# Patch embedding from fp16 pairs with 128 contraction rows, image loads behind the row stores

**Profile.** How to read it: one execution, slowest core, us unless ns; L and a number is a source line. 1 busy time by engine, 2 the same in 40 slices (tenths; PEclk the granted TensorE clock), 3 DMA queues, 4 the chain that set the end, 5 groups by cost and what they waited for, 6 DMA issues and landing times.

```text
span 3991.8 us, 113926 instructions
## 1 busy us (share of the span) xinstructions
PE 3544.0 (89%) x34868; PEld 3031.0 (76%) x34868; DVE 2963.2 (74%) x10928; ACT 2710.0 (68%) x8224; POOL 2224.6 (56%) x4063
## 2 busy tenths in 40 slices
PE   2289999999999999999999999999979999999994
PEld 1188888888888888888888888889856666666663
DVE  6879989898888888888888889889944444444431
ACT  1188888788788788788788778788735545555552
POOL 0046656555556556556556556556646656566664
PEclk9999999999999999999999999999989999999997
DMA  7871211211211211211111211111023333333335
GB/s 231 274 240 35 51 35 37 49 35 36 49 35 39 46 35 36 49 35 41 45 35 38 47 35 43 42 35 39 11 49 60 62 59 60 58 63 60 59 55 122
DMA packets 209003, 245.98 MB, mean 62 GB/s; under 512 B 37897, under 2 KB 188346, under 8 KB 204666
## 3 DMA queue, kind: packets, MB, share of 16 engines
q1 hardware_dynamic: 155258, 195.48, 18.1%
q0 software_dynamic: 53248, 43.84, 7.8%
HBM read 161.21 MB, written 87.61 MB: 62 GB/s over the span
## 4 chain that ended last, share of the span: by engine, by line
PE 35%; DVE 28%; issue 19%; POOL 11%; ACT 3%; SPq 1%; DVEq 1%; DMA 1%; POOLq 1%; ACTq 0%
PE banks L626 7%; POOL SUM L1347 7%; PE banks L582 6%; DVE PT L990 4%; PE banks L564 4%; PE banks L518 4%; DVE L L982 3%; PE banks L721 3%; DVE banks L968 3%; PE banks L590 3%; DVE L L979 3%; PE banks L610 2%; PE banks L603 2%; DVE OT L1152 2%; DVE wpart L931 2%
## 5 line engine op out<-in xcount | busy, mean ns | idle before, releaser
L1260 POOL TENSOR_SCALAR P<-P,rinv,nreg 98x98 f32<-98x98 f32 (+1 forms) x1536 | 795.6, 527 | 846.6 <-DVE rinv L1007 841.2
L1347 POOL DMA_INDIRECT SUM<-stream,desti x320 | 523.6, 1636 | 352.5 <-issue 337.7
L626 PE MATMUL banks<-wo,OT 128*98 128x192 f16 x6912 | 655.8, 251 | 26.6 <-DVE OT L1152 25.5
L828 ACT ACTIVATE P<-banks,nm 98x98 f32<-98x98 f32 (+1 forms) x1536 | 570.4, 377 | 143.7 <-DVE nm L968 140.5
L582 PE MATMUL banks<-XT,L 128*98 128x98 f16 (+1 forms) x7680 | 655.5, 234 | 1.7 <-DVE L L982 1.7
L626 PEld LDWEIGHTS banks<-wo,OT 128*98 128x98 f16 x6912 | 600.3, 127 | 49.6 <-DVE OT L1152 46.3
L809 ACT ACTIVATE L<-xT,q 128x196 f16<-128x196 f32 x1536 | 617.7, 452 | 9.3
L518 PE MATMUL banks<-zT,w13t 128*128 128x490 f16 x2560 | 574.9, 372 | 19.9 <-DVE w2t L953 11.5
L564 PE MATMUL banks<-wtok,X 96*98 96x192 f32 x2048 | 551.6, 379 | 0.7 <-DVE hbuf L1051 0.7
L582 PEld LDWEIGHTS banks<-XT,L 128*98 128x98 f16 x7680 | 540.1, 130 | 3.3 <-DVE L L982 2.3
L1172 DVE TENSOR_TENSOR raw<-banks,raw 128x490 f32<-128x490 f32 x256 | 171.1, 668 | 483.3 <-ACT raw L869 477.1
(11 more groups left out here) (191 smaller groups left out, 6580.0 us busy)
## 6 DMA issues: line engine op xcount, KB each, us to landing
X<-x SPq DMA_DIRECT2D x384, 189.0 KB, 3.9
stream<-L_attn_wte SPq DMA_DIRECT2D x28, 1344.0 KB, 5.9
BUF<-empty SPq DMA_DIRECT2D x64, 375.2 KB
rows<-BUF SPq DMA_DIRECT2D x64, 375.2 KB
SUM<-hout SPq DMA_DIRECT2D x64, 147.0 KB
out<-SUM SPq DMA_DIRECT2D x8, 1176.0 KB, 17.8
r<-L_ffn_w SPq DMA_DIRECT2D x64, 96.0 KB
SUM<-stream,desti POOLq DMA_INDIRECT x320, 3.4
```

The lines of the kernel that those rows point to most:

```text
L626: mm = pe.matmul(o, OT[:, p, op, k, R * half:R * half + R], wo[:, wp, 3 * q + k, :], start=(q == 0 and half == 0 and k == 0 and (op, wp) = ...
L828: sc.activation(P[:, h % 4, cols], banks[0:R, h % 2, cols], ACT.Exp, bias=nm[:, h % 2, half:half + 1], scale=-1.0, accum_out=sums[:, h % 4 ...
L1260: po.tensor_scalar(P[:, h % 4, cols], P[:, h % 4, cols], rinv[:, h % 4, half:half + 1], nreg[:, half:half + 1], ALU.mult, ALU.mult).then_i ...
L1347: po.indirect_dma_start(SUM, bass.IndirectOffsetOnAxis(ap=desti[:, pc, m, :], axis=0), yout[:, pc, m, :], None, bounds_check=N + CHUNK - 1 ...
```

**Timings so far.**

| what | value |
|---|---|
| median of 3 runs | 3950.6 us |
| profiled execution, its own time | 3993.67 us |
| its span in the trace | 3991.8 us |
| TensorE matmul busy | 3544.0 us (89%) |
| VectorE busy | 2963.2 us (74%) |
| ScalarE busy | 2710.0 us (68%) |
| GpSimd busy | 2224.6 us (56%) |
| mean granted TensorE clock | 0.965 of full speed |

**Computes.**

```python
patches = _patchify(x, 16)                       # (64, 196, 768)
h = einsum('bnd,hd->bnh', patches, tok_W) + b    # (64, 196, 192)
h = h + attn(_layernorm(h), ln_w, W_qk, W_o, wte)      # uses mean(wte, axis=0)
h = h + ffn(_layernorm(h), gate_w, w13, w2, norm_w)    # cap 3920 rows for each expert
```

**Change tried.** The image is loaded by two times eight DMAs onto all 128 partitions: partition 8r+k holds pixel row r of a patch, shifted by 2k columns, so that one term contracts 128 pixels, and six terms (three channels, two columns) make 768. Each pixel thus lies in SBUF up to eight times. ScalarE makes an fp16 high part in six pieces with the tokens contiguous, GpSimd subtracts it from the pixels to get an fp16 low part. TensorE sums three fp16 products for each of the six terms (high x high, low x high, high x low): 36 matmuls an image instead of 16 in fp32. The weights get a high and a low part in the preamble. In a step, SyncE issues the zero fill and the row store first, and then loads the image t+4 (before: t+3, at the start of the step). `rows`, `zT` and `raw2` share memory.

```diff
-TOK_STEPS = [3, 2, 2, 2, 1, 1, 1, 1, 1, 1, 1]
+TOK_STEPS = [6, 5, 5, 5, 3, 2, 2, 2, 2, 2, 2]
+PIECES = [28, 28, 42, 28, 28, 42]
-        wtok = sb("wtok", [96, 8, E])
+        wtok = sb("wtok", [128, 2, 6, E], F16)
+        xtok = sb("xtok", [128, 2, 2, 6, TOK], F16)
 def load_x(at):
-                wait_first(sp, x_al, 9 * at.t)
                 for half in (0, 1):
...
-                    for g in range(3):
-                        sp.dma_start(X[32 * g + half:32 * g + 32:2, 0:GRID * SIDE].rearrange("p (m w) -> p m w", w=SIDE)[:, :, 0:XCOLS],
-                                     src[g]).then_inc(x_in, 16)
+                    wait_first(sp, x_lo, 6 * (at.t - 1) + 3 * half + 3)
...
+                    for k in range(8):
+                        dst = X[k:128:8, m * SIDE:(m + n) * SIDE].rearrange("p (b w) -> p b w", w=SIDE)[:, :, 0:XCOLS]
+                        src = rows_of[:, 2 * k:2 * k + XCOLS].rearrange("(b r) w -> r b w", r=PATCH)
+                        sp.dma_start(dst, src).then_inc(x_in[half], 16)
 # SyncE, end of the preamble
+            load_x(At(1, 0))
 # SyncE, step
-                if nxt:
-                    a = at.shift(3)
-                    if not (isinstance(a.t, int) and a.t >= IMAGES):
-                        load_x(a)
                 if isinstance(at.t, int) and at.t < 2:
                     ... # zero fill, a third of 64 x 375 KB
                 if prev2:
                     ... # waits for hout_done, row store
+                if nxt:
+                    a = at.shift(4)
+                    if not (isinstance(a.t, int) and a.t >= IMAGES):
+                        load_x(a)
 # TensorE, tok
-                    half, q = n // 8, n % 8
-                    mm = pe.matmul(pACC[0:R, half * E:half * E + E], xtok[:, at.par, R * half:R * half + R, q],
-                                   wtok[:, q, :], start=(q == 0), stop=(q == 7))
+                    half, q, k = n // 18, n // 3 % 6, n % 3
+                    xp, wp = ((0, 0), (1, 0), (0, 1))[k]
+                    mm = pe.matmul(pACC[0:R, half * E:half * E + E], xtok[:, at.par, xp, q, R * half:R * half + R],
+                                   wtok[:, wp, q, :], start=(q == 0 and k == 0), stop=(q == 5 and k == 2))
 # ScalarE, slots 4 to 9 (before: align in slots 3 to 11)
+            def high_x(at, u):
+                if u == 0:
                     wait(sc, tok_done, at.t - 1)
+                sc.wait_ge(x_in[u // 3], 128 * (at.t + 1))
+                sc.activation(tokens_of(xtok[:, at.par, 0], u), pixels_of(u), ACT.Copy).then_inc(x_hi, 1)
 # VectorE, preamble
+            for q in range(6):
+                ve.wait_ge(pt_act, 3 + q)
+                ve.scalar_tensor_tensor(out=wtok[:, 1, q, :], in0=banks[:, q % 2, 0:E], scalar=WTS, in1=wtok[:, 0, q, :],
+                                        op0=ALU.mult, op1=ALU.subtract).then_inc(wtok_lo, 1)
 # GpSimd, slots 5 to 10
+            def low_x(at, u):
+                wait_first(po, x_hi, 6 * at.t + u + 1)
+                po.tensor_tensor(tokens_of(xtok[:, at.par, 1], u), pixels_of(u), tokens_of(xtok[:, at.par, 0], u),
+                                 ALU.subtract).then_inc(x_lo, 1)
```

More of the change, by code:

```diff
@@ L48 @@
 W13S, W2S = 16.0, 16.0
+WTS = 2.0 ** 8
 SC = 1.0 / (QS * float(E) ** 0.5)
@@ L53 @@
 TOK_SLOTS = [5, 6, 7, 8, 9, 10, 11, 0, 1, 2, 3]
-TOK_STEPS = [3, 2, 2, 2, 1, 1, 1, 1, 1, 1, 1]
+TOK_STEPS = [6, 5, 5, 5, 3, 2, 2, 2, 2, 2, 2]
+PIECES = [28, 28, 42, 28, 28, 42]
+PIECE_AT = [0, 28, 56, 98, 126, 154]
 WROWS = 14
@@ L57 @@
 WREST = VOCAB - WCHUNKS * WROWS * 128
-XCOLS = SIDE - 8
+XCOLS = SIDE - 14
 class At:
@@ L119, in build @@
         raw = sb("raw", [128, 2304])
[L120 to L127, removed]
+        small = sb("small", [12, 3, 256])
+        X = sb("X", [128, 3 * GRID * SIDE])
+        xblk = X[:].rearrange("p (n j w) -> p n j w", j=3, w=PATCH)
+        xtok = sb("xtok", [128, 2, 2, 6, TOK], F16)
         hbuf = sb("hbuf", [R, 2, 2, E])
@@ L168, in build @@
         hout = sb("hout", [R, 2, 2, E])
-        rows = sb("rows", [R, 2, 5, ROW])
-        zT = sb("zT", [128, 2, 3, CHUNK], F16)
+        slots = sb("slots", [128, 10 * ROW + 3 * CHUNK])
+        rows = slots[0:R, 0:10 * ROW].rearrange("p (c r e) -> p c r e", c=2, r=5)
+        zT = slots[:, 10 * ROW:].bitcast(F16).rearrange("p (c a s) -> p c a s", c=2, a=3)
+        raw2 = slots[0:64, 0:2304]
         w13t = sb("w13t", [128, 2, 4, 2 * HID], F16)
@@ L207, in build @@
         empty_out = sem("empty_out")
-        x_in = sem("x_in")
-        x_al = sem("x_al")
+        x_in = [sem(f"x_in{i}") for i in range(2)]
+        x_hi = sem("x_hi")
+        x_lo = sem("x_lo")
+        wtok_lo = sem("wtok_lo")
         tok_done = sem("tok_done")
@@ L305, in wait, with pixels_of, tokens_of @@
                 eng.wait_ge(s, n)
+        def pixels_of(u):
+            return xblk[:, PIECE_AT[u]:PIECE_AT[u] + PIECES[u], :, 0:2].rearrange("p n j q -> p j q n")
+        def tokens_of(plane, u):
+            return plane[:, :, PIECE_AT[u]:PIECE_AT[u] + PIECES[u]].rearrange("p (j q) n -> p j q n", q=2)
         def wait_first(eng, s, n):
@@ L353, in load_x @@
             def load_x(at):
-                wait_first(sp, x_al, 9 * at.t)
                 for half in (0, 1):
-                    src = x[bass.ds(at.t, 1), :, :, 8 * half:8 * half + XCOLS].rearrange("o c h w -> (o c h) w")
-                    src = src.rearrange("(m g r) w -> g r m w", g=3, r=PATCH)
-                    for g in range(3):
-                        sp.dma_start(X[32 * g + half:32 * g + 32:2, 0:GRID * SIDE].rearrange("p (m w) -> p m w", w=SIDE)[:, :, 0:XCOLS],
-                                     src[g]).then_inc(x_in, 16)
+                    wait_first(sp, x_lo, 6 * (at.t - 1) + 3 * half + 3)
+                    m, n = 21 * half, 21
+                    rows_of = x[bass.ds(at.t, 1)].rearrange("o c h w -> (o c h) w")[m * PATCH:(m + n) * PATCH, :]
+                    for k in range(8):
+                        dst = X[k:128:8, m * SIDE:(m + n) * SIDE].rearrange("p (b w) -> p b w", w=SIDE)[:, :, 0:XCOLS]
+                        src = rows_of[:, 2 * k:2 * k + XCOLS].rearrange("(b r) w -> r b w", r=PATCH)
+                        sp.dma_start(dst, src).then_inc(x_in[half], 16)
             def load_wte(k):
@@ L397, in _ @@
             load_wte(2)
-            sp.wait_ge(pt_done, 17)
+            sp.wait_ge(pt_done, 13)
             for r, lo, hi in ((raw, 0, 128), (raw2, 128, E)):
@@ L483, in _ @@
             pe.wait_ge(raw2_in, 16)
-            for q in range(8):
+            for q in range(6):
                 if q >= 2:
[L486 to L489, removed]
+                    pe.wait_ge(wtok_lo, q - 1)
+                bank = banks[:, q % 2, 0:E]
+                sel = raw[:, 0:768].rearrange("p (j k q) -> p j k q", j=3, q=2)[:, q // 2, :, q % 2]
+                sel2 = raw2[:, 0:768].rearrange("p (j k q) -> p j k q", j=3, q=2)[:, q // 2, :, q % 2]
                 pe.transpose(bank[:, 0:128], sel, id32[:]).then_inc(pt_done, 1)
@@ L501, in _ @@
                     n = 3 * q + k
-                    pe.wait_ge(pt_dve, n) if n >= 2 else pe.wait_ge(pt_act, 10)
+                    pe.wait_ge(pt_dve, n) if n >= 2 else pe.wait_ge(wtok_lo, 6)
                     bank = banks[:, n % 2, 0:E]
@@ L558, in tok @@
                 if i == 0:
-                    pe.wait_ge(x_al, 9 * (at.t + 1))
+                    pe.wait_ge(x_lo, 6 * (at.t + 1))
                     wait(pe, h_done, at.t)
@@ L758, in _ @@
             sc.activation(nwT[:], pT[:, 16:32].rearrange("p (a b) -> p a b", a=2), ACT.Copy, scale=W13S).then_inc(pt_act, 1)
-            for q in range(8):
+            for q in range(6):
                 sc.wait_ge(pt_done, 3 + 2 * q)
-                sc.activation(wtok[:, q, :], banks[0:96, q % 2, 0:E], ACT.Copy).then_inc(pt_act, 1)
+                sc.activation(wtok[:, 0, q, :], banks[:, q % 2, 0:E], ACT.Copy, scale=WTS).then_inc(pt_act, 1)
             for n in range(3 * PAIRS):
-                sc.wait_ge(pt_done, 18 + n)
+                sc.wait_ge(pt_done, 14 + n)
                 sc.activation(wo[:, 0, n, :], banks[:, n % 2, 0:E], ACT.Copy, scale=WOS).then_inc(pt_act, 1)
@@ L775, in unit2 @@
                               ACT.Copy, scale=W2S).then_inc(u2_hi, 1)
[L777 to L783, removed]
-                    wait(sc, tok_done, at.t - 1)
[L785 to L792, removed]
+            def high_x(at, u):
+                if u == 0:
+                    wait(sc, tok_done, at.t - 1)
+                sc.wait_ge(x_in[u // 3], 128 * (at.t + 1))
+                sc.activation(tokens_of(xtok[:, at.par, 0], u), pixels_of(u), ACT.Copy).then_inc(x_hi, 1)
+            for u in range(6):
+                high_x(At(0, 0), u)
             for v in range(PER_EXPERT):
@@ L795, in _ @@
                 unit2(v, v % 2, 0, v // 2)
-            for n in range(9):
-                align(At(0, 1), n)
+            for u in range(6):
+                high_x(At(0, 1), u)
```

(24 more changed lines are left out.)

**Forecast.** The prediction took TensorE to set the pace of the steps before and VectorE after. From 3951 us it took 180 for shorter steps and added 50 for preamble and first-step stalls: about 3825 us, range 3740 to 3930.

**Outcome.** New time over old: 1.063, so slower.

The kernel became slower: 4204.4 us (median of 4 runs, 4194.4 to 4209.9) against 3948.5 us, a ratio of 1.063 with a 95% interval of 1.058 to 1.068. The profiled executions differ by less, 4208.1 - 3991.8 = 216 us in their spans, since the one of before lay some 45 us above its median.

The account below looks back on a forecast made before the run.

Parts of the forecast that it names:

- GpSimd has room: In the steps, GpSimd gains six subtractions of about 0.6 us each and can take them.
- the steps leave VectorE as it is: In the steps, VectorE's work stays at 37.7 us a step, making it the longest engine as TensorE falls to about 35.0.
- The gain of 2.8 us a step: In the attention steps, a step falls from 42.5 to 39.7 us, saving 180 us in 64 steps.
- The forecast of 39.7 us: Length of an attention step after the change, with VectorE busy 95% of it.
- The cost of the start: Preamble: three images bring 10 MB more, 20 us unhidden; first steps: images 3 to 5 queue behind zero fills, some 30 us.
- The load "just fits": In each step, the 4.5 MB image load takes 18 us, wanted some 15 us (first half) and 25 us (second) into the next.
- The feared path to a slower kernel: Load at half rate, some 37 us an image, stalls ScalarE every step: 43.5 us steps, 4060 us; slower by over 0.5%: 0.09.

**Why the prediction was wrong.**

The forecast was 3825 us; the kernel took 4204 us, 6.3% more than before. The main cause is the low part of the image, which GpSimd now subtracts in six pieces a step. These subtractions hold up VectorE, which was right behind TensorE in the steps. With them cut to 2 pixels a partition and all else left, the step fell from 44.89 to 42.04 us, 2.85 us or some 165 us in 58 steps, and the ratio from 1.063 to 1.016. Added alone to the kernel before, with nothing waiting for them, they made it 4.4% slower.

**"GpSimd has room", and the steps leave VectorE as it is.** This step of the prediction failed: it gave GpSimd six more instructions a step and put their cost to VectorE at nothing. That GpSimd was busy only 58% of the time is a mean, and says nothing of VectorE. What matters is the stretch in which the pieces stand. A step has twelve slots; one step's slots 6 to 9, first of the kernel before and then after the change (length, busy us of PE, PEld, DVE, ACT, POOL, granted clock, DMA share, GB/s):

```profile
1015.90:1030.80 14.90, 14.23 (x154) 13.01 (x153) 14.29 (x60) 12.38 (x39) 11.10 (x26) 1.00 0.01 2
```

```profile
1094.80:1111.30 16.50, 12.93 (x155) 11.67 (x154) 15.96 (x60) 11.57 (x39) 13.55 (x30) 1.00 0.39 70
```

VectorE is busy 96% here before and 97% after, with the same 60 records; they only take longer, 15.96 us for 14.29. GpSimd goes from 11.1 to 13.6 us of these slots. The instructions of VectorE that grow, called by what they write, are `xf` and `z` (two each in a step), from 0.372 to 0.894 us and from 0.439 to 0.601, and the two kinds of `L` (twelve each) by 0.04 to 0.06 us in the mean. VectorE's work went from 37.3 to 40.2 us a step. In that step after the change, one of the pieces runs while `xf` does (start, length, in us):

```profile
1104.97 1.69 DVE L1041 TENSOR_SCALAR xf<-h,mv,pw 98x192 f32<-98x192 f32 x2
1105.08 0.81 POOL L1262 TENSOR_TENSOR xtok<-X,xtok 128x252 f16<-128x252 f32 x1
```

For `L` the overlap decides. Between 500 and 2600 us after the change, the 121 `L` over 128 partitions that ran beside a new subtraction took 0.80 us in the mean; the 392 beside GpSimd's other work, its subtraction for `V` left out, took 0.43 us. The kernel before had shown this: its 49 `L` beside the subtraction for `V` took 0.84 us, its 50 beside nothing 0.42 us. And from this very subtraction (98x384, 1.0 us) the prediction had taken the length of the new pieces.

The writes of the image DMA are not to blame: with loads cut to a seventh, `xf` stayed at 0.886 us. With fills in place of the subtractions, so that GpSimd wrote but did not read, `L` went back to 0.450 us (0.43 us beside a fill) while `xf` stayed long at 1.148 us.

The Trainium skill's page "SBUF — State Buffer", section "Who interferes with whom", says that GpSimd shares a port pair with VectorE; that a VectorE instruction with two SBUF inputs collides with a GpSimd instruction that reads SBUF but not with one that only writes; and that `tensor_scalar` can enter a mode that uses both port pairs and then collides with GpSimd too. `L` (two SBUF inputs) and `xf` (a `tensor_scalar`) behave that way here. By that rule the prediction should have counted a price on VectorE for each of GpSimd's new instructions.

**The gain of 2.8 us a step.** The prediction priced the 36 fp16 matmuls of an image at 0.095 us each, as the projection's, 3.4 us for 8.6; they took 0.134 us each, 4.8 us. Why they overlap less than the projection's was not looked into. And it let VectorE, the longest engine from then on, be busy 95% of a step for 89% before. With the loads cut to a seventh and the subtractions to 2 pixels, which leaves the lighter TensorE and ScalarE work alone, VectorE was busy 90% and the step took 41.70 us: a gain of 0.76 us, 44 us in all, not 180. The forecast of 39.7 us held for one step of two (39.3 us), but that one had taken only 40.2 us before. VectorE's idle time lies in part at the edge of the loop of two steps, where TensorE and VectorE both stand (VectorE for 1.2 us on average in the kernel before); the step that begins there took 44.1 us for 44.8 before. TensorE's share was itself swollen by the edge: its slow stretch behind it counts as busy.

**The cost of the start.** Forecast 20 us in the preamble and 30 us of stalls in the first steps; measured 37 and 39 us. The mechanism was right and the size low. Half of the preamble's loads were to be hidden; but two of the three images stand in the queue ahead of the table's loads and put off the last of these from 179.1 to 213.1 us, 17 us an image. In the steps, packets took 57.3% of 16 engines over 300 us for 37871, 73 ns each for the 54 ns of the smaller load. With the loads of the steps cut to a seventh, 26 of the 39 us came back.

**The load "just fits".** It did not quite: ScalarE waited 108 us for X between 500 and 2600 us, 2.3 us a step. But little of that wait reaches the step. With the subtractions in place, cutting the loads to a seventh made the mean step longer (45.81 for 44.89 us), since TensorE's clock then stayed low for longer behind the loop's edge (last section); with the subtractions at 2 pixels it made the step shorter by 0.34 us (41.70 for 42.04). Where the clock stayed low equally long, cutting the loads saved 0.3 to 1.1 us a step. The feared path to a slower kernel, ScalarE stalled in every step by a load at half the rate, was not the main one.

So in the traces, after minus before: 37 us preamble, 39 us first steps, and 58 steps of -0.76 us for the lighter work, +0.34 us for the load and +2.85 us for the subtractions, 141 us. That is the 216 us. The split of the last three goes by the order in which the costs were removed; the load and the subtractions do not simply add, and the clock may have a part in each.

**What to carry to other kernels.**

Before work is moved to GpSimd, look at what VectorE does in those very slots, and price the move on VectorE too: six instructions of 0.7 us, for which GpSimd had 40% idle time, cost 2.85 us a step because VectorE had only 4% in those slots. The trace before can show such a price: compare one VectorE instruction beside a GpSimd instruction and alone. Then try the same work alone in the old kernel, or look for slots where VectorE is idle (not tried here). And take the time of a step from a steady one: a mean over loop edges passes off as idle what no engine can use.

**What the runs showed of the hardware.**

The edge of the loop costs time, and a DMA load across it costs more. With the image load issued ahead of the row store, so that it was under way at the edge, TensorE and VectorE stood for up to 7.6 and 6.6 us there with nothing to wait for in the profile (1.2 us for VectorE in the same stretch with the store first), and that step of two grew from 45.6 to 54.9 us. No row names the wait, but the profile's instruction queues fit it. Between 500 and 2600 us, at each of 21 edges with the load ahead, VectorE went on 1.1 to 2.0 us after a transfer of these queues had ended, and that transfer had begun 3.6 to 4.1 us after VectorE stopped. With the store first, VectorE went on 0.8 to 1.7 us after such a transfer, which had begun about 1 us before VectorE stopped. So the engines seem to wait for instructions there, which come some 5 us later when the image has the DMA engines.

The Trainium skill's page "Runtime: NRT & Kernel Launch", section "Instruction fetch mechanics", says that a taken branch to a target outside the window makes the engine fetch it by DMA before it goes on. The trace agrees so far as VectorE goes on soon after such a transfer, and the gap grows when the DMA engines are full, at a share above 1.0 in the profile's rows.

Behind the edge the granted clock falls. Stretches of the kernel before, which end at the return to full speed:

```profile
1037.50:1040.00 2.50, 1.07 (x5) 0.81 (x6) 1.05 (x7) 0.87 (x3) 2.26 (x4) 0.78 0.46 129
1040.00:1042.50 2.50, 2.50 (x19) 2.11 (x18) 1.30 (x3) 0.83 (x5) 1.45 (x4) 0.50 0.48 118
...
1050.00:1052.50 2.50, 2.50 (x31) 2.25 (x32) 0.54 (x2) 1.39 (x6) 0.00 (x0) 1.00 0.00 0
```

TensorE was busy for 1.07 of 2.5 us at the edge, then ran at 0.50 of full speed (1.2 GHz) although always busy, with 19 matmuls in 2.5 us for 31 in the last row.

How long the clock stays low behind an edge differs from edge to edge and from kernel to kernel. Ten us from an edge, in the change as made and with the loads cut to a seventh:

```profile
1075.00:1085.00 10.00, 8.67 (x106) 8.10 (x106) 7.45 (x34) 5.94 (x23) 5.44 (x11) 0.99 0.98 189
```

```profile
1064.00:1074.00 10.00, 9.01 (x59) 8.26 (x60) 5.52 (x27) 4.19 (x16) 4.17 (x9) 0.52 0.29 68
```

Take pairs of steps, from one edge to the next, between 450 and 2650 us. With the loads cut, 22 of 23 pairs held some 10 us on end at half speed, in the change as made 6 of 23. A pair with such a stretch took 92.2 us with the loads cut and 92.7 us in the change; the other pairs of the change took 88.8 us. So the odd step, which holds the stretch, grew by 2.3 us when the loads were cut, while the even one shrank. With the subtractions at 2 pixels it was 4 of 25 pairs, and with the loads cut as well 12 of 25. Why cutting the loads brings the longer stretch stays open. The clock does not explain the slower kernel: among pairs with the long stretch, the kernel before took 87.0 us, the change with subtractions of 2 pixels 87.5 us, the change 92.7 us and the kernel before with the subtractions added 92.7 us, so the subtractions cost 2.6 to 2.9 us a step there too.
